# A two-layer adaLN block on one core: a reordered prologue, and the second layer's attention and LoRA FFN joined in one stage

**Trace summary.** One profiled execution on the slowest core, in us unless ns is written; L12 is line 12 of the kernel. 1 busy time (PEld: TensorE's weight loads), 2 busy tenths in 40 slices (PEclk: granted clock), 3 DMA queues, 4 the chain that ended last, 5 costly groups with the idle time before them and its releaser, 6 DMA issues. The chain is left out here.

```text
span 601.3 us, 10256 instructions
## 1 busy us (share of the span) xinstructions
PE 535.4 (89%) x3740; PEld 440.3 (73%) x3740; DVE 407.5 (68%) x1059; ACT 329.7 (55%) x587; POOL 190.0 (32%) x237
## 2 busy tenths in 40 slices
PE   5489999899989999899999999999998629999993
PEld 3468767776767788697888888888887517888873
DVE  5896968796686857476968677776959253567632
ACT  4878777766667886566555445555541013443440
POOL 3412220240020021133646372735535221233211
PEclk9789999999999999899999999999999768999997
DMA  8400000000040000000000000000000000000101
GB/s 315 113 1 2 1 0 1 1 2 0 1 145 26 1 1 1 1 2 1 1 1 3 1 1 1 3 1 1 2 0 3 1 0 0 20 17 19 35 19 35
DMA packets 10657, 11.68 MB, mean 19 GB/s; under 512 B 720, under 2 KB 9360, under 8 KB 10352
## 3 DMA queue, kind: packets, MB, share of 16 engines
q1 hardware_dynamic: 9552, 10.50, 5.2%
q10 hardware_dynamic: 1056, 0.52, 0.3%
HBM read 8.92 MB, written 2.10 MB: 18 GB/s over the span
## 5 line engine op out<-in xcount | busy, mean ns | idle before, releaser
L1063 PE MATMUL bank<-ffn_g_hi,w_hi 128*128 128x512 f32 x288 | 116.8, 406 | 0.1
L1064 PE MATMUL bank<-ffn_g_lo,w_hi 128*128 128x512 f32 x288 | 114.0, 396 | 0.0
L1310 DVE TENSOR_TENSOR_SCAN att_decay<-bank,norm_out 128x512 f32<-128x512 f32 x64 | 77.6, 1214 | 34.0 <-PE bank L1616 34.0
L612 DVE TENSOR_TENSOR ffn_g_lo<-ffn_full,ffn_g_hi 128x512 fp32r<-128x512 f32 x96 | 67.2, 700 | 28.7 <-ACT ffn_full L851 27.4
L1624 PEld LDWEIGHTS bank<-att_qT,h_full 128*128 128x128 f32 x512 | 66.0, 191 | 5.6 <-issue 2.0
L1624 PE MATMUL bank<-att_qT,h_full 128*128 128x128 f32 x512 | 68.0, 276 | 0.6 <-DVE att_state L1334 0.6
L1063 PEld LDWEIGHTS bank<-ffn_g_hi,w_hi 128*128 128x128 f32 x288 | 54.3, 189 | 13.9 <-DVE ffn_g_lo L612 2.2
L1064 PEld LDWEIGHTS bank<-ffn_g_lo,w_hi 128*128 128x128 f32 x288 | 54.3, 188 | 11.7
L1504 ACT COPY att_qT<-bank 128x512 f32<-128x512 f32 x64 | 37.4, 588 | 44.5 <-PE bank L170 41.1
L851 ACT ACTIVATE ffn_full<-bank,cols 128x512 f32<-128x512 f32 x64 | 44.6, 697 | 26.8 <-PE bank L1064 22.0
L1318 DVE TENSOR_TENSOR att_prob<-bank,att_decay 128x512 f32<-128x512 f32 x64 | 42.8, 668 | 22.1 <-issue 20.7
(11 more groups left out here) (226 smaller groups left out, 1241.1 us busy)
## 6 DMA issues: line engine op xcount, KB each, us to landing
w_raw<-in_w_all SPq DMA_DIRECT2D x2, 1152.0 KB, 9.4
out<-lora_res SPq DMA_DIRECT2D x8, 256.0 KB, 2.3
x<-in_x SPq DMA_DIRECT2D x3, 512.0 KB, 11.8
stage<-in_sel SPq DMA_DIRECT2D x1, 640.0 KB, 7.5
v_raw<-in_v_all SPq DMA_DIRECT2D x1, 576.0 KB, 5.9
x<-in_x ACTq DMA_DIRECT2D x2, 256.0 KB, 3.3
w_raw<-in_w_all SPq DMA_DIRECT2D x1, 512.0 KB, 4.8
gain_attn<-in_WqT SPq DMA_DIRECT2D x1, 512.0 KB, 3.2
```

The source lines that it names most:

```text
L612: dve.tensor_tensor(lo, full[j % 4][:, :], hi.bitcast(F32), ALU.subtract).then_inc(low, 1)
L1063: pe.matmul(acc, w[0], x[0], start=start, stop=False)
L1064: return pe.matmul(acc, w[0], x[1], start=False, stop=stop)
L1310: dve.tensor_tensor_scan(decay[at % ND][:, :], bank("decay", b, k)[:, :], ident4[:, :], 0.0, ALU.mult, ALU.add).then_inc(decay_ready, 1)
```

**Old kernel.**

- time, median of 3 runs: 605.44 us (604.17 to 606.7)
- profiled execution, its own time: 603.37 us
- its span: 601.3 us
- mean granted TensorE clock: 0.962
- TensorE matmul busy: 535.4 us (89%)
- TensorE weight load busy: 440.3 us (73%)
- VectorE busy: 407.5 us (68%)
- ScalarE busy: 329.7 us (55%)
- GpSimd busy: 190.0 us (32%)

**Computes.**

```python
x = L0_attn_x                                            # (8, 512, 128) float32
mod = (_silu(L0_c) @ L0_wmod).reshape(8, 6, 1, -1)       # sa, ca, ga, sb, cb, gb; |ga|, |gb| at least 0.25
h = _layernorm(x) * (1 + ca) + sa
x = x + ga * _L0_attn_ref(h, ...)    # h @ Wp + bp, scan h = lam * h + u, C, @ Wo + bo, + h, layernorm
h = _layernorm(x) * (1 + cb) + sb
x = x + gb * _L0_ffn_ref(h, ...)     # silu(h@w1)*(h@w2), gelu(@h1), gelu(@h2), @w3, weights -1, 0, 1, hidden 512
mod = (_silu(L1_c) @ L1_wmod).reshape(8, 6, 1, -1)
h = _layernorm(x) * (1 + ca) + sa
x = x + ga * _L1_attn_ref(h, ...)    # gated linear attention, 8 heads, state 128x32 a head
h = _layernorm(x) * (1 + cb) + sb
x = x + gb * _L1_ffn_ref(h, ...)     # _mole, relu, _mole

def _mole(x, W, b, A, Bm, Rw):
    gates = softmax(x @ Rw)                              # 3 experts
    z = einsum('bsd,edr->ebsr', x, A)                    # rank 8 each
    zg = z * transpose(gates, (2, 0, 1))[..., None]
    return x @ W + b + einsum('ebsr,erh->bsh', zg, Bm) / 8
```

**Patch.** In the prologue the weights' last part is split in two, so that there are four sums. The first sum is made before the gains are spread, VectorE instead of ScalarE copies `cw`, TensorE starts with 13 matmuls of ones into an unused bank, the second sequence's `z` moves ahead of the rest of the modulation vectors, and on VectorE the update of the first sequence and the flag move ahead of the modulations. The FFN's first two tiles (gate and up) issue their four products with the high half as soon as that is written, and the four with the low half after it. In the first layer's loop a few small steps move by one tile.

`linear_attention` and `lora_ffn` become one block. During the last attention sequence the LoRA work of sequence 0 begins (its norm, transposition, rank product and first routing); layer 1 and layer 2 of sequence 0 stand between the parts of the last sequence's attention. The LoRA buffers are views of the attention's. The normalised tiles and both forms of the input come from ScalarE (VectorE did the norm's last step and the rounding before), the transposition of the next sequence moves from behind layer 1 to behind its second tile, the loop is written out, and the barrier between the two stages is gone. The bodies of the LoRA steps are the ones of before but for names.

```diff
-        linear_attention(nc, r, psum)
-        lora_ffn(nc, r, psum, out)
+        attention_lora(nc, r, psum, out)
...
-    PARTS = (0, 1024, 3328, WCOLS)
-    PART = (0, 1, 1, 1, 2, 2, 2)
+    PARTS = (0, 1024, 3328, 4864, WCOLS)
+    PART = (0, 1, 1, 1, 2, 2, 3)
     SUMS = len(PARTS) - 1
...
-                load_w(1)
-                load_w(2)
+                for k in (1, 2, 3):
+                    load_w(k)
...
+                    dve.wait_ge(cleared, 3)
+                    for s in slots:
+                        at = slice(s * SD, (s + 1) * SD)
+                        dve.tensor_copy(cw[at, s, :], bank("cw", 0)[at, 0:D]).then_inc(cw_ready, 1)
                     moments_in(2)
-                    dve.wait_ge(cleared, 3)
                     dve.wait_ge(lam_ready, 1)
                     scan(0)
                     moments_in(3)
                     moments_out(0)
                     centre(0)
+                    update_centred(0)
+                    dve.wait_ge(mm, full_at("flag", 0))
+                    dve.tensor_scalar(r["w_inexact"][:, :], bank("flag", 0)[0:1, 0:1], 0.0, None, ALU.is_gt).then_inc(w_flagged, 1)
+                    moments_ffn(0)
                     dve.wait_ge(mm, full_at("mod", 1))
                     modulations(2, 8, bank("mod", 1))
-                    update_centred(0)
-                    moments_ffn(0)
-                    dve.wait_ge(mm, full_at("flag", 0))
-                    dve.tensor_scalar(r["w_inexact"][:, :], bank("flag", 0)[0:1, 0:1], 0.0, None, ALU.is_gt).then_inc(w_flagged, 1)
                     moments_out(1)
                     apply_ffn(0)
                     centre(1)
...
-                    modulate(act, r, h[s][0][:, :], bank("ffn", b)[:, :], 0, 2, b)
+                    modulate(act, r, h[s][0][:, :], bank("ffn", b)[:, :], 0, 2, b).then_inc(ffn_h_high, 1)
...
-                    act.wait_ge(mm, full_at("cw", 0))
-                    act.wait_ge(cleared, 3)
-                    for s in slots:
-                        at = slice(s * SD, (s + 1) * SD)
-                        act.copy(cw[at, s, :], bank("cw", 0)[at, 0:D]).then_inc(cw_ready, 1)
                     act.wait_ge(bias_ready, 1)
                     bring_u(0)
+                    sum_piece(0)
                     for k in range(2):
                         spread(k)
-                    for k in range(SUMS):
+                    for k in range(1, SUMS):
                         sum_piece(k)
...
+                def warm(at, count):
+
+                    for _ in range(count):
+                        pe.matmul(psum[at][:, 0:P], r["ones"][:, :], r["ones"][:, :], start=True, stop=True)
+
                 def prepare(claim):
+                    pe.wait_ge(ones_set, 1)
+                    warm(7, 13)
                     pe.wait_ge(silu_ready, 1)
...
                     z(claim, 0)
+                    z(claim, 1)
                     pe.wait_ge(loaded_later, 32)
                     vectors(claim, 1, LATER)
-                    z(claim, 1)
-                    pe.wait_ge(ones_set, 1)
                     pe.wait_ge(w_summed, SUMS)
                     ps = claim(pe, "flag", 0)
                     for k in range(SUMS):
...
+                    def first_tiles():
+
+                        pe.wait_ge(w_high, 1)
+                        pe.wait_ge(ffn_h_high, 1)
+                        accs = []
+                        for j in range(2):
+                            for what, col in (("gate", W1), ("up", W2)):
+                                ps = claim(pe, what, 0, j)
+                                weights = w(col + j * P, 0, 0)[0 if rounded else 1]
+                                pe.matmul(ps[:, :], weights, h[0][0][:, :] if rounded else h[0][0][:, :].bitcast(F32), start=True, stop=False)
+                                accs.append((ps, weights))
+                        pe.wait_ge(h_low, 1)
+                        for ps, weights in accs:
+                            pe.matmul(ps[:, :], weights, h[0][1][:, :] if rounded else h[0][1][:, :].bitcast(F32), start=False, stop=True).then_inc(mm, 1)
+
                     flip_ffn(claim, 0)
-                    pe.wait_ge(w_high, 1)
+                    first_tiles()
                     for i in range(PAIRS):
                         e = 2 * i + 2
                         for j in range(N):
-                            if j < N0:
+                            if i == 0 and j < 2:
+                                pass
+                            elif j < N0:
                                 layer0(i, j)
                             else:
...
+            hid_home = [2, 3]
+
+            def hidden(b):
+                return [(("hid", b, m), hid_home[(b + m) % 2]) for m in range(KH)]
+
+            def ends(b):
+                return [(("e", b, q), 4 + 2 * (b % 2) + q) for q in range(2)]
+
+            def turn(b):
+                more, back = b + 1 < B, b > 0
+                uses = hidden(b)
+                if b == 1:
+                    uses.append((("y", LAST, 0), 1))
+                if more:
+                    uses.insert(2, (("flip", B + b + 1, 0), 0))
+                if back:
+                    uses.append((("ranks", b - 1, 1), hid_home[b % 2]))
+                if more:
+                    uses.append((("down", b + 1, 0), 1))
+                uses += ends(b)
+                if more:
+                    uses.append((("ranks", b + 1, 0), 0))
+                return uses
+
+            uses = [(("flip", B + 1, 0), 0)] + hidden(0) + [(("state", LAST, 0), 6), (("state", LAST, 1), 7), (("inside", LAST, 1), 0), (("down", 1, 0), 1)]
+            uses += ends(0) + [(("cross", LAST, 0), 6), (("cross", LAST, 1), 7), (("ranks", 1, 0), 0)]
+            for b in range(1, B):
+                uses += turn(b)
+            return uses + [(("ranks", LAST, 1), hid_home[B % 2])]
+
+        ATT_USES = [("alpha", 0, 0), ("v", 0, 0), ("v", 0, 1)] + [("q", 0, k) for k in range(NH)]
         for b in range(B):
-            USES += step_uses(b)
-        USES += [("cross", B - 1, 0), ("cross", B - 1, 1), ("y", B - 1, 0)]
-        AT = {use: n for n, use in enumerate(USES)}
+            ATT_USES += step_uses(b)
+        USES = [(use, n % RING) for n, use in enumerate(ATT_USES)] + lora_uses()
+        AT = {use: n for n, (use, _) in enumerate(USES)}
...
+                def route(b, k):
+
+                    s = b % 2
+                    if b == 0 and k == 0:
+                        dve.wait_ge(gated, LAST)
+                        dve.wait_ge(stack_set, 4)
+                    dve.wait_ge(ring_mm, full("e", b, 1) if k else full("down", b, 0))
...
+                        if k == 6 and b == LAST - 1:
+                            moments(B + 1)
+                        if k == 4 and b == LAST:
+                            route(0, 0)
                         if k == 7 and b:
                             add(b - 1)
-                states(B - 1)
-                across(B - 1)
-                add(B - 1)
+                states(LAST)
+                moments(B + 2)
+                route(1, 0)
+                across(LAST)
+                for b in range(1, B):
+                    route(b - 1, 1)
+                    if b == 1:
+                        add(LAST)
+                    if b + 2 < B:
+                        moments(B + b + 2)
+                    if b + 1 < B:
+                        route(b + 1, 0)
+                    scale(b - 1)
+                route(LAST, 1)
+                scale(LAST)
...
+                def clear_stack():
+                    pool.wait_ge(outer_ready, 2 * LAST)
+                    pool.wait_ge(gated, LAST)
+                    for k in range(2):
+                        for s in slots:
+                            pool.memset(stack[k][s], 0.0).then_inc(stack_cleared, 1)
+                    pool.wait_ge(stack_cleared, 4)
+                    for k in range(2):
+                        for s in slots:
+                            ones = stack[k][s].rearrange("p t (q n) -> p t q n", q=3)[:, :, 0:3:2, ER:ER + 1]
+                            pool.memset(ones, 1.0).then_inc(stack_set, 1)
+
+                def finish(b):
+                    s = b % 2
+                    pool.wait_ge(scaled, 2 * b + 2)
+                    if b >= 2:
+                        pool.wait_ge(stored[s], 16 * (b // 2))
+                    pool.tensor_tensor(res[s], r["x"][:, b, :, :], upd[s], ALU.add).then_inc(res_ready, 1)
+
...
+                        if k == 5 and b == LAST:
+                            clear_stack()
+                        if k == 7 and b < LAST:
...
-                join(B - 1)
-                gate(B - 1)
+                        if k == 7 and b == LAST - 1:
+                            rescale(B + 1)
+                low_h(B + 1)
+                rescale(B + 2)
+                join(LAST)
+                gate(LAST)
+                for b in range(1, B):
+                    if b + 1 < B:
```

(128 more changed lines are left out.)

437 lines of the change are left out of this document (131 added, 306 removed).

**After the run.** Change in run time: -4.4%.

The changed kernel took 579.38 us (median of 4 runs, 577.59 to 579.76), the kernel before 606.07 us on the same chip (median of 4, 604.17 to 607.41). The ratio is 0.9556, 95% interval 0.9522 to 0.9590, so about 26.9 us less. The profiled execution of the changed kernel took 577.59 us; its span is 575.7 us, 25.6 us shorter than the 601.3 us of before.

What follows compares the result with a forecast made beforehand. TensorE was taken to bound the kernel nearly everywhere, but not in the stretches the change touches. The terms summed as 605.4 - 19 - 4 - 2.5 = 579.9, so 580 us, with a range of 571 to 591 us.

Steps and rivals of the forecast that it cites:

- the join of the stages: Boundary of attention and LoRA stage, 460 to 500 us: TensorE's idle time and lower clock come back; 19 us credited.
- the LoRA steps: TensorE's eight waits for ScalarE's h, 5.2 us, are covered by the earlier transposition; two lie in the start; 4 us credited.
- the front: Prologue and first-layer loop: high-half start about 1.5 us, earlier flag perhaps 0.5, moved loop steps 0 to 1; 2.5 us credited.
- What was held back: Boundary: VectorE, busy all 5.00 us from 460 to 465, must also take the first routing chain, behind GpSimd's clearing.
- The step for the prologue: First FFN matmul, at 30.76 us: starting on the high half saves about 1.5 us, the earlier flag perhaps 0.5.
- the loop: First-layer loop: its moved steps give 0 to 1 us.
- The way in which the prediction said that the kernel could become slower: First routing stalls VectorE, 20 us lost; LoRA steps wait for ScalarE, 1 us each; about 608 us; chance of slower 0.03.

Runs made afterwards that it cites:

- the changed front alone: The changed prologue and first-layer loop ahead of the two separate old stages, against the kernel before: 598.32 us, ratio 0.9898.

**Why the prediction was right, and where its terms were off.**

The total was forecast at 580 us and measured at 579.4. That it is so close is luck: two terms were too large by 1.8 and 1.4 us (the join of the stages and the LoRA steps) and one too small by 2.3 us (the front). The main cause of the gain is the joined stage: alone it took the kernel from 605.5 to 584.9 us (ratio 0.9665), the changed front alone to 598.3 us (0.9898, 5.1 us by its trace).

**The boundary: 19 us credited, 17.2 measured.** The argument was that TensorE was idle for 19.9 of 40 us between the attention's last sequence and the LoRA stage and ran at a lower clock besides, with a ceiling of 24.5 us, and that a part had to be held back for the first routing behind GpSimd's clearing. Both halves of it held. The gain has two parts. With sequence 0's layer 1 and 2 put behind the attention's last output product again, the stretch grew by 7.5 us in the trace (the whole kernel by 5 to 5.8 us), and TensorE waited 5.33 us for GpSimd's join and gate: that much is the filling of the drain. The remaining 9.7 us are the stage's entry. In the kernel before:

```profile
477.45 3.58 PE L1671 MATMUL bank<-att_wo,att_outer 128*128 128x128 f32 x16 [5.35 <-issue]
481.06 0.69 DVE L1346 TENSOR_TENSOR x<-x,bank 128x512 f32<-128x512 f32 x1 [8.09 <-PE bank L1671]
482.73 0.87 DVE L217 BATCH_NORM_STATS2 lora_stats<-x 128x6 f32<-128x128 f32 x4 [0.98 <-PEq L149]
...
488.12 1.60 DVE L1839 MEMSET lora_stack<- 128x384 f32 x4
...
489.99 1.11 PE L244 MATMUL bank<-cols,lora_out 128*128 128x128 f32 x4 [8.96 <-DVE lora_stack L1844]
```

The attention ended at 481.75 us and the first transposition of the LoRA stage was at 489.99: a barrier, two norms and the clearing of the stacks, one after the other, 8.2 us. Then came the rank product, routing and the first tiles of layer 1, all at half clock until about 500.8 us. In the joined stage this stands within the last attention sequence. The 9.7 us are what this saves less the new wait of 7.1 us. How much of them is the barrier itself and how much the norm and the clearing was not run apart.

**What was held back is real, and was one wait.** TensorE stood idle for 7.1 us for the stack of the first routing, because the routing's tiles lie in memory of the attention and VectorE waited until GpSimd's gate of sequence 6 (460.63 us) and its clearing of all four stacks (462.5 us) were done. With the first stack and its small tiles in dead gain tiles, cleared a sequence earlier, and no wait for that gate, TensorE's wait fell to 3.4 us, the granted clock from 460 to 465 us was 1.00 instead of 0.67, and the kernel took 572.6 us. The prediction blamed a busy VectorE (5.00 of 5 us in the kernel before); in the changed kernel VectorE was itself idle for 5.02 us there. What was late was GpSimd, the engine that still used the memory.

**The LoRA steps: 4 us credited, 2.6 measured.** The argument was that the earlier transposition covers TensorE's waits for ScalarE's form of the input, eight in all with 5.2 us, two of them at the start. The mechanism was right: with the transposition moved back behind layer 1 alone, a step took 11.64 us instead of 11.18, with five waits of 0.5 us. The size was not: six of eight equal shares would be 3.9 us, but the two waits at the start, 0.87 and 0.92 us, are the longest, and one of the other six (0.65 us) fell in the stretch counted as boundary. The five that are left, 0.48 to 0.64 us each, add up to 2.7 us. A total of waits has to be divided into its single ones before a share of it is credited.

**The front: 2.5 us credited, 4.8 measured.** The step for the prologue was right: the first FFN matmul came 3.4 us earlier, 1.4 us by starting on the high half (1.5 forecast) and 2.0 us by the earlier transposition (0.5 forecast), and 2.4 us were left two tiles later, against 2 credited. The transposition's part was under-sized because nothing was asked of the "issue" in its row, the time for which the profile names no cause. TensorE loads the flag and branches on it, and 4.45 us lay between flag and transposition before, with the tile ready 2 us ahead of it; with the flag alone moved later, to 23.04 us, the transposition moved from 25.37 to 27.61 us though its tile was ready at 24.20. In the changed kernel 4.87 us lie between them and the row names the tile (ready at 24.50), so what is last there stays open. The step that failed is the loop, with 0 to 1 us for its moved steps. It gave 2.4 us: the lead grew from 2.4 to 4.8 us, 1.85 of it between 152 and 204 us, where the wait of the FFN's transposition for the normalised tile went from 2.36 to 0.49 us as that transposition moved by one tile. This is read from the two traces; the moves of the loop were not run alone, nor were the 13 matmuls of ones. The granted clock reads 1.00 in the first 15 us of both kernels, but the products right behind the ones are faster: the first six take 0.83 us instead of 1.42, and those of the state, with other moves of the prologue beside, start at 14.32 instead of 15.51 us. So a part of the earlier flag may be theirs. The first FFN transposition is at half clock in both (1.09 and 1.08 us).

**The end: nothing credited, 0.8 us measured, but not by the change.** From layer 2 of the last sequence to the end it took 14.55 instead of 15.36 us, about half of it in the last four products, 0.66 us at full clock instead of 1.11. The joined stage with the old front has the same instructions there and took 15.5 us, its last four products 1.12; the changed kernel with only the flag moved did the same. Which of the two comes out differs from one execution to another.

**The way in which the prediction said that the kernel could become slower** had a stall of the first routing (20 us) and a longer LoRA step. The stall came, with 7.1 us, and the step became shorter: ScalarE had room for the norm, busy for 24.5 of the 40 us from 500 to 540 us.

With the first routing's tiles in the dead gain tiles, one cast of that routing took 1.52 us. The page "SBUF — State Buffer" of the Trainium skill, section "SBUF: two separate sides", says that VectorE in a two-port mode and GpSimd share a port pair as an exclusive lock, and that the later one blocks for the other's whole instruction. The trace agrees: the cast ended at 459.64 us, just after GpSimd's 1.80 us product at 459.53, and it took 0.26 us where GpSimd did not run.

"Advanced Engine Details and Errata" of the Trainium skill, section "Control Flow Timing", gives about 108 ns for a compare-and-branch. The kernel before and the one with only the flag moved later have 4.4 us from the flag to the first matmul behind the branch, 0.49 us of them the load of the flag's register; so the branch by that figure is a small part, and what the rest is stays open.

**What to carry to other kernels.**

When two stages are joined, look for the first instruction of the later one that writes memory of the earlier one: what that instruction waits for, the last reader of that memory and whatever one semaphore covers beside it, sets the new wait, not the engine that looks busiest in the old profile. Divide a row's total of waits into its single ones, with their stretch and clock, before crediting a share. Where TensorE waits with "issue" behind a branch on data, treat the instruction that makes the condition as the critical one: here the value's later place alone cost 1.2 us by the medians and 1.8 us in the trace. And before a gain at the very end of a trace is credited, see whether other executions with the same code there have it.

**What the runs showed of the hardware.**

- From a flag that TensorE loads and branches on to the next matmul it took 4.4 us in three kernels (4.45 us before; 4.43 us with the flag moved to 23.04 us; 4.43 us with the joined stage alone, flag at 23.12). It stands in the trace as idle time by "issue".
- A VectorE cast of 128x192 took 1.52 us instead of 0.26 while GpSimd ran a 1.80 us product, and ended with it.
- Idle time cost twice: around the end of the 7.1 us wait the granted clock was 0.67 and 0.64 in two windows of 5 us, and the four transpositions behind it took 1.09 us instead of 0.60; with the wait at 3.4 us the granted clock stayed at 1.00.
- A granted clock of 1.00 at the start of a trace did not mean full speed: both kernels show it in the first 15 us, yet the same six products took 1.42 us as TensorE's first work and 0.83 us behind the matmuls of ones.
